# Four of the eight stacking transfers of a convolution input move from SyncE's queue to ScalarE's

## The edit

The four transfers into `xp` are issued by ScalarE. It issues them in the step after the one in which it wrote the chunk, behind a wait for its own write (`chunk_hi`); for chunk 3, the last of unit 0, directly behind the last step; at the start of the program directly behind each write. They count on the same semaphores as before. SyncE keeps the four into `xs`, which wait for GpSimd's rest, and all loads and stores.

```
@@ stack_chunk, on SyncE
                         sp.dma_start(xs[64 * part:64 * part + 64, r0:r0 + CH, :],
                                      xring[64 * f:64 * f + 64, q % 2, part, :, :]).then_inc(xs_in[q % 2], 16)
-                for odd in range(2):
-                    for f in range(2):
-                        m0 = (f * HALF + q * CH) // 2 + 1 - odd
-                        sp.dma_start(xp[64 * odd:64 * odd + 64, m0:m0 + CH // 2, :],
-                                     xring[64 * f:64 * f + 64, q % 2, 0, 1 - odd:CH:2, :]).then_inc(xs_in[q % 2], 16)
@@ ScalarE
+            def stack_pairs(nn, q):
+                act.wait_ge(S["chunk_hi"], nn * NCH + q + 1)
+                for odd in range(2):
+                    for f in range(2):
+                        m0 = (f * HALF + q * CH) // 2 + 1 - odd
+                        act.dma_start(xp[64 * odd:64 * odd + 64, m0:m0 + CH // 2, :],
+                                      xring[64 * f:64 * f + 64, q % 2, 0, 1 - odd:CH:2, :]).then_inc(xs_in[q % 2], 16)
@@ inverse, on ScalarE
                     if e % 2 == 0 and q < NCH:
                         ring_hi(nn, q, q % 2, xc[:, (q + 1) % 2, :], q // 2 if q >= 2 else None)
+                    elif q < NCH:
+                        stack_pairs(nn, q)
                     if e == 0:
                         small()
+                if p == 0:
+                    stack_pairs(nn, SPLIT - 1)
@@ start of the program, on ScalarE
             for q in range(NCH):
                 ring_hi(0, q, q % 2, x0[:, q * CK:(q + 1) * CK], q // 2 if q >= 2 else None)
+                stack_pairs(0, q)
```

## The computation

```
# layer 0: group norm, then a mixture of four 3x3 convolutions with weights picked per image
a = _gn(x)
aw = softmax(relu(mean(a, (2, 3)) @ att_w1.T) @ att_w2.T)         # (16, 4)
x = x + einsum("bkohw,bk->bohw", conv3x3(a, conv_w), aw)
# layer 1: group norm, dual-tree wavelet transform, block-wise complex MLP on the six bands, inverse
yl, yh = _dtcwt_fwd(_gn(x))             # filters of 13 and 19 taps along rows and columns
r1, i1 = relu(complex_mult(yh, w1) + b1)
r2, i2 = complex_mult((r1, i1), w2) + b2
x = x + _dtcwt_inv(yl, (r2, i2))
```

## The kernel as it stood

| | before |
|---|---|
| median of 3 runs (lowest to highest) | 3889.08 us (3884.16 to 3894.86) |
| profiled execution, its own time / span | 3885.53 / 3883.7 us |
| busy: PE / PEld / DVE / ACT / POOL | 89 / 78 / 68 / 53 / 41 % |
| granted TensorE clock, mean | 0.993 |
| share of the chain that ended last: SyncE's issues at L277 / L282 | 2.2 / 2.2 % |
| `xs` transfers / `xp` transfers | 476 of 114 KB / 476 of 57 KB |
| VectorE idle at L844 until a load of `xc` landed | 124.0 us in 48 waits, longest 5.3 |

### One profiled run, no edit

How to read it: one execution, slowest core, us unless ns; L and a number is a source line. 1 busy time by engine, 2 the same in 40 slices (tenths; PEclk the granted TensorE clock), 3 DMA queues, 4 the chain that set the end, 5 groups by cost and what they waited for, 6 DMA issues and landing times.

```text
span 3883.7 us, 145916 instructions
## 1 busy us (share of the span) xinstructions
PE 3455.7 (89%) x59253; PEld 3045.6 (78%) x59253; DVE 2653.8 (68%) x4421; ACT 2056.3 (53%) x3740; POOL 1582.4 (41%) x1420
## 2 busy tenths in 40 slices
PE   1899998989889899989998999999898998989988
PEld 1788787887878778777787778878788787877877
DVE  4766767767677676766767676676776767767676
ACT  1563645636465463655636556364563646546365
POOL 2533534434344443434424353353443534444343
PEclk9999999999999999999999999999999999999999
DMA  5133230332303223131231313323033230322313
GB/s 126 30 76 88 67 78 21 87 76 67 83 24 96 60 67 92 37 95 39 67 97 45 90 30 76 88 67 74 26 84 80 67 83 21 98 61 67 92 34 92
DMA packets 330290, 266.90 MB, mean 69 GB/s; under 512 B 266016, under 2 KB 297648, under 8 KB 329648
## 3 DMA queue, kind: packets, MB, share of 16 engines
q1 hardware_dynamic: 329648, 257.69, 26.8%
HBM read 122.62 MB, written 51.38 MB: 45 GB/s over the span
## 4 chain that ended last, share of the span: by engine, by line
issue 33%; PE 28%; POOL 21%; SPq 6%; DVE 5%; DMA 3%; ACT 3%; POOLq 1%; DVEq 0%; ACTq 0%
POOL R L1195 12%; PE PS L369 10%; PE PS L375 7%; POOL TL L1214 4%; POOL RP L1205 3%; PE PS L484 3%; DMA xc<-in_x 2%; SPq L277 2%; PE PS L507 2%; SPq L282 2%; PE PS L479 1%; PE PS L470 1%; ACT zr L707 1%; ACT I L729 1%; DVE Y L816 1%
## 5 line engine op out<-in xcount | busy, mean ns | idle before, releaser
L1195 POOL TENSOR_TENSOR R<-zr,R 128x672 f16<-128x672 f32 x416 | 607.1, 1459 | 666.6 <-DVE R L987 666.6
L816 DVE TENSOR_TENSOR Y<-PS,Y 128x256 f32 (+3 forms) x896 | 456.9, 551 | 204.5 <-ACT Y L715 203.3
L369 PE MATMUL PS<-w,xs 128*128 128x192 f16 (+2 forms) x6750 | 496.6, 233 | 85.9 <-DMA x<-I 44.9
L1199 POOL TENSOR_TENSOR xring<-xc,xring 128x896 f16<-128x896 f32 x112 | 210.5, 1879 | 866.5 <-ACT xring L738 866.5
L369 PEld LDWEIGHTS PS<-w,xs 128*128 128x128 f16 x6750 | 478.4, 99 | 92.4 <-issue 51.6
L707 ACT ACTIVATE zr<-PS,b1s 128x448 f32<-128x448 f32 (+1 forms) x896 | 435.8, 539 | 204.7 <-POOL R L1195 173.4
L427 PE MATMUL PS<-zr,m1w 64*128 64x336 f16 x5376 | 464.6, 304 | 19.6 <-ACT zr L707 17.8
L980 DVE SCALAR_TENSOR_TENSOR zr<-PS,scol,zr 128x672 f16<-128x672 f32 x448 | 407.2, 912 | 98.5 <-ACT zr L699 94.6
L682 ACT CAST x<-PS 112x512 f32 (+1 forms) x224 | 131.1, 585 | 620.4 <-PE PS L375 620.4
L441 PEld LDWEIGHTS PS<-m2w,R 128*64 128x64 f16 x10752 | 224.0, 112 | 292.6 <-issue 201.4
L729 ACT CAST I<-PS 112x896 f16<-112x896 f32 x256 | 231.7, 905 | 396.1 <-PE PS L484 396.1
(11 more groups left out here) (133 smaller groups left out, 7937.2 us busy)
## 6 DMA issues: line engine op xcount, KB each, us to landing
xc<-in_x SPq DMA_DIRECT2D x448, 224.0 KB, 3.6
xs<-xring SPq DMA_DIRECT2D x476, 114.0 KB, 2.7
out<-O SPq DMA_DIRECT2D x256, 196.0 KB, 3.3
xp<-xring SPq DMA_DIRECT2D x476, 57.0 KB, 2.2
zr<-in_cw SPq DMA_DIRECT2D x17, 864.0 KB, 4.4
Y<-in_x SPq DMA_DIRECT2D x14, 224.0 KB, 5.6
cw_last<-in_cw SPq DMA_DIRECT2D x1, 288.0 KB, 2.8
xc<-in_m1raw SPq DMA_DIRECT2D x1, 256.0 KB, 2.7
```

Of the source, the lines that this page charges most:

```text
L369: mm(PS[:, 6 + slot, lo * C:(hi + 1) * C], xsw[:, bass.ds((kk * ROWS + row) * WP + dx, LW)], w16[:, w0:w0 + (hi - lo + 1) * C], start=(row ...
L816: return v.tensor_tensor(o, a, b_, op)
L1195: v.tensor_tensor(bands(slot, 1), rt[:, :, :, :], bands(slot, 0), ALU.subtract).then_inc(S["r_lo"], 1)
```

## Measured

New time over old: 0.986, so faster.

The changed kernel takes 3834.11 us (3833.27 to 3834.47, 4 runs) against 3887.64 us of the kernel before in the same session: ratio 0.986, 95% interval 0.9843 to 0.9877, 53.5 us less.

A forecast was written before the change was run, and what follows sets the result against it. The prediction took SyncE's ordered queue to be in the way where the change acts. Gains of 11 us at the start, 42 in unit 1 and nothing in unit 0 sum to 53 us, giving 3836 us, range 3802 to 3863.

The forecast's parts named there:

- Unit 1: Inverse of unit 1: chunk 6's load leaves SyncE 2.60 us sooner, within VectorE's 3.92 us idle, gaining 16 x 2.6 = 42 us.
- Start: Program start: seven chunks at some 3.65 us each on ScalarE against 5.2 on SyncE, counted as 11 us gained.
- Unit 0: Unit 0: the 2.37 us wait shrinks, but chunk 3's issues stand ahead of unit 1's first scaling; counted as nothing.
- ScalarE's room: Unit 1: ScalarE idles 2.66 us in the step that gets the issues, which four issues just fill.
- The prediction's main way to a slower kernel: Issues of 3.69 us overrun ScalarE by 1.1 us in seven chunks, losing 123 us: 3959 us; slower given 0.08.

## Afterwards

### Why the prediction was right, term by term

The forecast was 3836 us, in a range of 3802 to 3863; the kernel took 3834.1. The main cause is that the load of chunk 6 no longer stands behind the pair copies of chunk 4, its four transfers into `xp`, in SyncE's ordered queue: with that one chunk's pair copies moved to ScalarE and all else as before, the kernel gained 44.5 us, with an interval of 34 to 53, of the 53.5 that the whole change brought. The sum came out close partly by luck: two terms that were counted as nothing, 14 us lost and 12 gained, nearly cancelled, and with the pair copies of chunk 3 put back on SyncE the kernel took 3800.0 us, just below the range.

- **Unit 1, counted as 16 x 2.6 = 42 us.** The step was that the load of chunk 6 leaves 2.60 us sooner, within the 3.92 us for which VectorE sat idle. The mechanism held: the stretch from the attention's logits to VectorE's fp16 cast of the convolution weights, in which that load is waited for, shrank by 2.8 us per image, 45 us. The 3.92 us came from one image; the mean was 3.85 us, and it fell by 2.9 us to 0.92, somewhat more than the 2.60 us of the moved issues. At least part of the surplus is that the load's own two issues went faster, 1.36 us in the mean against 1.70. Nearly all of the 2.9 us counted. SyncE's share of the whole chain of waits (SPq) fell from 6% to 1%, and in this stretch the chain of the kernel after runs through TensorE; the chain before and after:

```profile
issue 33%; PE 28%; POOL 21%; SPq 6%; DVE 5%; DMA 3%; ACT 3%; POOLq 1%; DVEq 0%; ACTq 0%
...
PE 35%; issue 33%; POOL 21%; DVE 4%; ACT 3%; DMA 2%; SPq 1%; POOLq 1%; DVEq 0%; ACTq 0%
```

- **Start, counted as 11 us.** The first convolution started at 70.12 us instead of 79.70, 9.6 us. A chunk took ScalarE some 3.8 us rather than 3.65, since its ring writes also waited for the copies into `xs`. With the start alone changed the kernel gained 18 us, 10 of them at the start in its trace; the other 8 are unexplained, in a kernel whose runs before the change spread over 19 us.

- **Unit 0, counted as nothing.** This is the step that was off: the stretch from the bias of unit 0 to the hidden layer of the next attention grew by 0.9 us per image, 14 us in all. The prediction named both sides, a shorter wait for the loads and the four issues of chunk 3 ahead of ScalarE's first scaling of unit 1, and took them to balance. With chunk 3's four issues back on SyncE and the rest of the change kept, the kernel took 3799.99 us and the stretch was 105.3 us, against 106.25 before and 107.12 after. So the rest of the change brings 1.0 us here and the four issues take 1.8; by the clock they cost 34 us, about two fifths of what the change could have brought.

- **Not in the sum.** The stretch from the end of unit 1 into the next convolution shrank by 0.8 us per image, 12 us; VectorE's wait for the first load of the statistics fell from 32.8 to 27.5 us. And what the change could have brought, 85 us, is some 23 more than the pair copies of chunk 4 and of the start brought alone (44.5 and 18); the other chunks were not tried one by one.

- **ScalarE's room, said to be just filled by four issues in 2.66 us of idle time.** The prediction's main way to a slower kernel was that issues of 3.69 us would overrun this room by 1.1 us in each chunk. Slow issues did come: 34 of the 112 groups of four in the loop took over 3 us on ScalarE (median 2.65, longest 3.99). But there was more room: the issues began with the eviction and ran beside it (both at 517.01 us in the trace of the kernel after), so it was 0.91 + 2.66 = 3.57 us. Issues of 3.70 us there put 3.86 us between two evictions, against 3.56 with issues of 2.65, a delay of 0.3 us. The forecast of 3959 us, if every chunk took 3.69, therefore overstated the loss even for such issues.

- **Order or second queue.** With chunk 4's pair copies left on SyncE but put behind the load, the kernel took 3854.0 us: 31 of the 44.5 us are a matter of order. The other 13 were lost ahead of the cast of the weights (22.9 us from the logits, against 21.7 with ScalarE issuing), where VectorE now also waited for stores, 29.7 us over the run against 1.7. Whether they need a second queue is not shown: a place further back on SyncE was not tried.

The Trainium skill, "DMA: Bandwidth & Descriptors", section "Issuing engines are not separate DMA queues", says that starting transfers from several engines saves only the sequencer's time to start them, usually small beside the transfer. The traces agree that one issue is the smaller part: a median 0.62 us on SyncE, where one such copy landed a median 2.2 us after its issue. But issues add up in a queue: four in a row held the load back by 2.60 us, and taking them out of its way brought 44.5 us.

### What to carry to other kernels

In a queue that is worked off in order, ask of each load which transfers stand ahead of it that nobody needs sooner: putting them behind the load, on the same queue, gave 31 of 44.5 us here. When transfers move to a computing engine, look at each place where they land in its program: all places but one together brought 85 us here, and that one, directly ahead of an operation that TensorE waited for, took 34 of them back. A row that charges an engine's idle time to another engine hides its own issues, which are not counted as busy; look for them in its queue's timeline. And read a wait in every turn of a loop before its size goes into a sum: the one that mattered here ran from 2.69 to 5.25 us over the images.

### What the runs showed of the hardware

ScalarE issued transfers while its activation was still running: the issues and the 0.91 us eviction started in the same moment where the issue waited only for an older write (517.01 us), and the issues came 0.03 us behind the end of the write (455.95 to 455.98) where they had to wait for it. Four issues took 2.60 to 3.99 us on ScalarE in the loop of the kernel after, as they had taken 2.59 to 3.87 on SyncE before, with medians of 2.65 and 2.62. The two issues of the load of chunk 6 took 1.18 to 2.65 us behind eight copies (over 2 us in 7 of 16 images) and 1.18 to 2.23 behind four (over 2 us in 2 of 16); what held the slow ones was not tried apart.
